# One kernel in another written order: single convolution steps, all periods written out, the chunks of x first in the load queue

## The chip, the cores and the metric

One Trainium2 chip, eight cores, one program on all of them. The metric is the device time of the slowest core in microseconds. Each core makes 128 of the 2 x 512 tokens and reads all weights itself.

## What is computed

A Mamba-2 block and a quantised feed-forward block, each with a residual and a layer norm behind it:

```python
h = x * rsqrt(mean(x * x) + EPS) * norm_w
gate, hBC, dt = split(h @ in_proj_w.T)            # 8192, 8192 + 1024 + 1024, 128
hBC = silu(causal_conv(hBC, conv_w, conv_b))      # 4 taps along the tokens
dt = softplus(dt + dt_bias); A = -exp(A_log)
# chunks of 128 tokens: decayed products C B^T within a chunk (Y_diag), states from past chunks (Y_off)
y = Y_diag + Y_off + Dp * hid
y = rmsnorm_by_group(y * silu(gate)) * gnorm_w
x = layernorm(x + x + y @ out_proj_w.T)           # the block's own residual and the outer one
f = (silu(x @ gate_proj) * (x @ up_proj)) @ down_proj   # int4-range weights, scale and zero per 128 rows
out = layernorm(x + f)
```

## The kernel before

A core takes a window of 512 tokens (four chunks), its own chunk the last. The 128 heads go in G = 8 groups of 16; a group is a *period*. Every float32 weight unit (128 x 1024) is loaded into a ring of five slots (`wst`), split into a bf16 high part by ACT (`split_unit`, `hi`, L1024) and a low part by POOL (`lo`, L2108) in a ring of eight (`wr`), and used in three bf16 matmuls per product (`three`, L479 to L481).

A period has 12 *items* of the input projection (`item(g, i)`): h0 to h3, B, C, h4, h5, g0, h6, h7, g1. An item is 12 matmuls of up to 512 columns into one PSUM bank. From item 12 on (of all groups) they alternate between two banks, so an item waits until the one two before it has left its bank. For g0 and g1 one ACT instruction frees the bank (`silu_gate`). For the other ten it is the convolution: ACT makes the first tap from the bank (`tap`, L1053), DVE adds the other three (`conv`, L1558), and the third frees the bank (`dve_conv`). Then `silu`, transposition into tokens on PE (`hid_tokens`, L604), weighting by the decays on DVE (`x2_weighted`, L1605), and the split by ACT and POOL (`x2_hi`, `x2_lo`).

Beside that run scores, decay exponents, products within a chunk (`masked`, `decay_logs`, `decays`, `m_scores`, `y_diag`), the states and what comes from them (`states`, `state_hi`, `state_lo`, `y_from_state`, `state_decayed`, `y_state_sum`, `gated`), and the output projection of the group before (`y_channels`, `y_hi`, `y_lo`, `project_out`, `add_out`). `zero_terms` (L1725 to L1730) and `scale_parts` (L1735 to L1739) are two chains of small DVE steps that prepare the feed-forward block. In it, `scale_rows(f)` spreads scales on PE (L740), `scaled(f)` multiplies on DVE (L1713), and `ffn_hi`, `ffn_lo` split.

The engines run in parallel and meet through semaphores only. The order on each engine is the order in which these functions are called, written by hand: period 0 and 1 as lists, periods 2 to 6 as one loop body in each engine's block, period 7 and the feed-forward block as lists again. DMAs all stand in SP's queue, where a wait holds up what is behind it.

Of the kernel before, what the change touches and what calls it, by code (L numbers as in the profile page):

```python
# [12 lines left out]
P = 128  # L13
# [111 lines left out]
def program(nc, ctx, x, w_in, w_dt, convp, gnorm, norm_w, dt_bias, a_log, d_skip, past_mask, w_out,  # L125
            wgu, sgu, wdn, sdn, zs_z, zs_s, out, acs_dram, b_dram, zsg_dram, zsd_dram, scale_dram):
    def sb(name, shape, dt=F32):
# [91 lines left out]
        dve_fill dve_mv dve_acc0 dve_ms0 dve_xn dve_h dve_u dve_chain dve_dt dve_a dve_b dve_w dve_acsp dve_bp dve_tap dve_conv dve_CB dve_M  # L219
# [80 lines left out]
    with nc.Block() as block:  # L300

        @block.sync
        def _(sp):
# [104 lines left out]
            load_unit(2)  # L408
            load_unit(3)
            load_conv()  # L410
            load_unit(5)
            load_a_log()
            load_unit(4)
            load_unit(6)
            load_past()
            load_unit(7)
            load_gnorm()
            load_unit(8)
            load_d_skip()
# [36 lines left out]
            load_zero_terms()  # L456
# [3 lines left out]
            load_ffn(11)  # L460
            load_ffn(10)
            load_ffn(12)
            load_ffn(13)
            load_ffn(15)
            load_ffn(14)
            load_ffn(19)
            load_ffn(16)
            load_ffn(17)
            load_ffn(18)
            load_ffn(20)  # L470
# [5 lines left out]
        def _(pe):  # L476
# [341 lines left out]

            x_channels(0)
# [3 lines left out]
            item(0, 0)  # L823
            steps(0)
# [3 lines left out]
            item(0, 1)  # L828
            item(0, 2)
# [11 lines left out]
            item(0, 11)  # L841
            item(1, 0)
            b_channels()
            item(1, 1)
            item(1, 2)
            item(1, 3)
            scores(0)
            hid_tokens(0, 2)
            item(1, 4)
            hid_tokens(0, 4)  # L850
            item(1, 5)
            hid_tokens(0, 5)
            item(1, 6)
            hid_tokens(0, 6)
            hid_tokens(0, 3)
            hid_tokens(0, 7)
            decay_logs(0, 0)
            decay_logs(0, 1)
            decay_logs(0, 2)
            item(1, 7)  # L860
            decay_logs(0, 3)
            item(1, 8)
            states(0, 0)
            item(1, 9)
            states(0, 1)
            item(1, 10)
            y_diag(0, 0)
            hid_tokens(1, 0)
            hid_tokens(1, 1)
            item(1, 11)  # L870
            y_diag(0, 1)
            y_from_state(0, 0)

            for s in range(2, G - 1):
                p, g, o = s, s - 1, s - 2
                item(p, 0)
                y_from_state(o, 1)
                item(p, 1)
                scores(g)
                hid_tokens(g, 2)  # L880
                item(p, 2)
                y_channels(o, 0)
                item(p, 3)
                decay_logs(g, 0)
                decay_logs(g, 1)
                decay_logs(g, 2)
                decay_logs(g, 3)
                hid_tokens(g, 4)
                item(p, 4)
                hid_tokens(g, 5)  # L890
                y_channels(o, 1)
                item(p, 5)
                project_out(o, 0)
                hid_tokens(g, 6)
                project_out(o, 1)
                states(g, 0)
                item(p, 6)
                item(p, 7)
                project_out(o, 2)
                hid_tokens(g, 3)  # L900
                hid_tokens(g, 7)
                y_from_state(g, 0)
                project_out(o, 3)
                item(p, 8)
                item(p, 9)
                item(p, 10)
                y_diag(g, 0)
                states(g, 1)
                hid_tokens(p, 0)
                hid_tokens(p, 1)  # L910
                item(p, 11)
                y_diag(g, 1)

            g5, g6, g7 = G - 3, G - 2, G - 1
            y_from_state(g5, 1)
            y_channels(g5, 0)
            hid_tokens(g6, 2)
            scores(g6)
            decay_logs(g6, 0)
            item(g7, 0)  # L920
            item(g7, 1)
            hid_tokens(g6, 4)
            hid_tokens(g6, 5)
            decay_logs(g6, 1)
            decay_logs(g6, 2)
            decay_logs(g6, 3)
            item(g7, 2)
            item(g7, 3)
            y_channels(g5, 1)
            project_out(g5, 0)  # L930
            project_out(g5, 1)
            item(g7, 4)
            hid_tokens(g6, 6)
            hid_tokens(g6, 3)
            states(g6, 0)
            item(g7, 5)
            item(g7, 6)
            item(g7, 7)
            hid_tokens(g6, 7)
            project_out(g5, 2)  # L940
            project_out(g5, 3)
            item(g7, 8)
            item(g7, 9)
            item(g7, 10)
            hid_tokens(g7, 0)
            hid_tokens(g7, 1)
            y_diag(g6, 0)
            y_from_state(g6, 0)
            states(g6, 1)
            scores(g7)  # L950
            item(g7, 11)
            y_from_state(g6, 1)
            y_diag(g6, 1)
            y_channels(g6, 0)
            decay_logs(g7, 0)
            decay_logs(g7, 1)
            hid_tokens(g7, 2)
            hid_tokens(g7, 4)
            scale_rows(4)
            decay_logs(g7, 2)  # L960
            hid_tokens(g7, 5)
            project_out(g6, 0)
            y_channels(g6, 1)
            scale_rows(5)
            project_out(g6, 1)
# [43 lines left out]
            gate_up(5)  # L1009
            scale_rows(20)  # L1010
            gate_up(6)
            down(4)
            down(5)
            down(6)

# [1432 lines left out]
```

## Time and profile before

| | us |
|---|---|
| median of 3 timed runs | 474.73 (474.66 to 474.81) |
| the profiled execution | 473.92 |
| its span on the slowest core (core 4) | 471.9 |
| spans of the eight cores | 467.0 to 471.9 |
| PE busy | 433.0 |
| DVE, ACT, POOL busy | 396.7, 381.1, 374.0 |

The span runs from the first to the last instruction of a core, and the 2 us around it belong to the execution. In a row of the timeline stand start, duration, engine, line, operation, out<-in, shapes and count; in brackets the idle time of the engine before it and what ended that. The granted clock (PEclk) is the share of TensorE's full speed, 1.00 for 2.4 GHz and 0.50 for 1.2 GHz. Busy time of PE overstates its work a little: the ends of matmuls are modelled and overlap with the next.

### The profile page before, as it was taken

The page shows a single profiled execution, that of the slowest core. Times are in us where ns is not written, and L with a number is a line of the kernel's source. Part 1 is how long each engine was busy: PE and PEld are TensorE (multiplying, and loading weights), DVE is VectorE, ACT ScalarE, POOL GpSimd, SP SyncE. Part 2 cuts the span into 40 slices and gives each one's busy share as a digit, 9 for nine tenths or more (in the row PEclk, how much of TensorE's full clock was granted, in tenths as well). Part 3 has the DMA queues.
Part 4 walks back from the last instruction along what each step waited for, and adds up shares of the span by engine and source line. Part 5 has one row for each costly group of instructions (what it writes and reads, how often), then busy time and mean ns, then how long its engine had stood idle before and what let it go on. Part 6 is the DMA issues. An engine that isn't in the chain of part 4 may idle for free. (4 is left out here: it accounts for less than half of the span.)

```text
span 471.9 us, 8606 instructions; the slowest of 8 cores (467.0 to 471.9 us)
## 1 busy us (share of the span) xinstructions
PE 433.0 (92%) x2867; PEld 238.5 (51%) x2914; DVE 396.7 (84%) x642; ACT 381.1 (81%) x612; POOL 374.0 (79%) x248
## 2 busy tenths in 40 slices
PE   0999888999999898999899999999999999779995
PEld 0645444555455454555355545554655454427763
DVE  2479899799998799899989777977897799886974
ACT  3699868999986996899689998999999899443442
POOL 5779878688999599959798799779999998951430
PEclk9999999999999999999899999999999999877999
DMA  8645742466639443654445446634654443323400
GB/s 224 211 149 175 238 111 80 154 174 199 168 102 266 136 141 130 226 177 130 140 176 131 142 158 222 178 99 152 212 172 148 132 129 101 130 86 113 185 27 22
DMA packets 24379, 71.33 MB, mean 151 GB/s; under 512 B 6147, under 2 KB 6957, under 8 KB 24336
## 3 DMA queue, kind: packets, MB, share of 16 engines
q1 hardware_dynamic: 24336, 70.78, 48.3%
q8 instruction: 24, 0.39, 0.3%
q14 instruction: 19, 0.16, 0.1%
HBM read 70.09 MB, written 0.67 MB: 150 GB/s over the span
## 5 line engine op out<-in xcount | busy, mean ns | idle before, releaser
L2108 POOL TENSOR_TENSOR wr<-wst,wr 128x1024 bf16<-128x1024 f32 x104 | 224.0, 2173 | 13.4 <-ACT wr L1024 13.4
L1558 DVE SCALAR_TENSOR_TENSOR hid<-bank,cparam,hid 128x511 f32<-128x511 f32 (+2 forms) x192 | 142.6, 746 | 21.9 <-ACT hid L1053 16.9
L1024 ACT ACTIVATE wr<-wst 128x1024 bf16<-128x1024 f32 x104 | 107.8, 1054 | 5.6 <-DMA wst<-w_in 3.6
L479 PE MATMUL bank<-hT,wr 128*128 128x512 bf16 (+1 forms) x297 | 106.4, 362 | 3.7 <-DVE hid L1558 2.3
L480 PE MATMUL bank<-hT,wr 128*128 128x512 bf16 (+1 forms) x299 | 107.1, 362 | 0.4
L481 PE MATMUL bank<-hT,wr 128*128 128x512 bf16 (+1 forms) x299 | 107.1, 362 | 0.3
L2124 POOL TENSOR_TENSOR x<-x2f,x 128x512 bf16<-128x512 f32 x48 | 56.4, 1181 | 28.7 <-ACT x L1126 28.7
L1053 ACT ACTIVATE hid<-bank,cparam 128x512 f32<-128x512 f32 x64 | 49.7, 776 | 11.7 <-PE bank L481 10.8
L479 PEld LDWEIGHTS bank<-hT,wr 128*128 128x128 bf16 x304 | 29.8, 98 | 35.5 <-DVE hid L1558 5.1
L481 PEld LDWEIGHTS bank<-hT,wr 128*128 128x128 bf16 x304 | 29.8, 98 | 32.1
L480 PEld LDWEIGHTS bank<-hT,wr 128*128 128x128 bf16 x304 | 29.8, 98 | 29.2 <-issue 0.2
L2115 POOL TENSOR_TENSOR mh<-mf,mh 128x512 bf16<-128x512 f32 x32 | 39.5, 1244 | 5.6 <-ACT mh L1114 5.6
L1060 ACT ACTIVATE hid<-hid 128x512 f32<-128x512 f32 x64 | 37.7, 626 | 0.5 <-DVE hid L1558 0.4
L604 PE MATMUL bank<-ident,hid 128*128 128x128 f32 x256 | 36.2, 274 | 1.4 <-DVE x2f L1605 1.4
L604 PEld LDWEIGHTS bank<-ident,hid 128*128 128x128 f32 x256 | 29.9, 141 | 9.1 <-issue 2.7
L1605 DVE TENSOR_TENSOR x2f<-bank,w_state 128x512 f32<-128x512 f32 x48 | 32.6, 682 | 0.8 <-POOL x L2124 0.4
L1126 ACT ACTIVATE x<-x2f 128x512 bf16<-128x512 f32 x48 | 29.7, 627 | 3.4 <-DVE x2f L1605 3.4
L479 PE MATMUL bank<-wr,hT 128*128 128x512 bf16 x63 | 24.5, 390 | 4.4 <-DVE hid L1558 4.4
L481 PE MATMUL bank<-wr,hT 128*128 128x512 bf16 x63 | 24.5, 389 | 0.2
L481 PE MATMUL bank<-wr,yhl 128*128 128x512 bf16 x63 | 24.4, 387 | 0.2
L480 PE MATMUL bank<-wr,hT 128*128 128x512 bf16 x61 | 23.9, 392 | 0.1
L480 PE MATMUL bank<-wr,yhl 128*128 128x512 bf16 x61 | 23.6, 388 | 0.3
(284 smaller groups left out, 954.4 us busy)
## 6 DMA issues: line engine op xcount, KB each, us to landing
wst<-w_in SPq DMA_DIRECT2D x72, 512.0 KB, 4.7
wst<-w_out SPq DMA_DIRECT2D x32, 512.0 KB, 4.3
fst<-wgu SPq DMA_DIRECT2D x8, 512.0 KB, 5.5
wst<-wgu SPq DMA_DIRECT2D x6, 512.0 KB, 5.3
fw<-sgu SPq DMA_DIRECT2D x4, 512.0 KB, 8.2
wst<-wdn SPq DMA_DIRECT2D x4, 512.0 KB, 5.0
fst<-wdn SPq DMA_DIRECT2D x3, 512.0 KB, 4.7
hid<-x SPq DMA_DIRECT2D x4, 256.0 KB, 5.6
```

What stands on the lines that cost most here:

```text
L479: pe.matmul(out_ap, a_hi, b_hi, start=first, stop=False)
L480: pe.matmul(out_ap, a_hi, b_lo, start=False, stop=False)
L481: return pe.matmul(out_ap, a_lo, b_hi, start=False, stop=last)
L604: mm = pe.transpose(token_bank("t", t)[:, i * P:(i + 1) * P], hid[:, g % 2, half * NB // 2 + i, c * P:(c + 1) * P], ident[:, :])
L1024: act.activation(wr[:, 0, n % RS, :], wst[:, r % RW, :], ACT.Copy).then_inc(S["act_Wh"], 1)
L1053: act.activation(o, src, ACT.Identity, bias=cparam[:, g, i, 4:5], scale=cparam[:, g, i, 3:4]).then_inc(S["act_tap"], 1)
L1060: act.activation(o, o, ACT.Silu).then_inc(S["act_hs"], 1)
L1558: dve.scalar_tensor_tensor(out=o, in0=src, scalar=cparam[:, g, i, 3 - d:4 - d], in1=o, op0=ALU.mult, op1=ALU.add).then_inc(S["dve_tap"] if ...
L1605: dve.tensor_tensor(heads(x2f[:, i % 2, :]), heads(token_bank("t", t)[:, :]), half_heads(wst8[:, c, :], g, half), ALU.mult).then_inc(S["dv ...
L2108: pool.tensor_tensor(wr[:, 1, n % RS, :], wst[:, RAW_AT["unit", n] % RW, :], wr[:, 0, n % RS, :], ALU.subtract).then_inc(S["pool_Wl"], 1)
L2115: pool.tensor_tensor(mh[:, 1, qs, :].rearrange("p h i -> p (h i)"), mf[:, q % 2, :], mh[:, 0, qs, :].rearrange("p h i -> p (h i)"), ALU.su ...
L2124: pool.tensor_tensor(x2[:, 1, c, hs], x2f[:, i % 2, :], x2[:, 0, c, hs], ALU.subtract).then_inc(S["pool_X2l"], 1)
```

## The change

No operation is added or taken away but for semaphores; all five queues are ordered anew.

- `conv(g, name)` becomes `conv(g, name, d)`, one of the three steps d = 1, 2, 3. Steps 1 and 2 get a semaphore each, and step d waits for step d - 1 of the same channel block, as before. Of the 160 places where a step follows on its own forerunner, 110 stay neighbours and 50 have other work between them: by group 11, 4, 6, 5, 3, 9, 7, 5.
- The loop over periods 2 to 6 is written out in every block, each period with an order of its own. Periods 0, 1, 7 and the feed-forward block are ordered anew too.
- SP loads the four chunks of x first, then `norm_w`; `w_dt` and `dt_bias` come later. At the end five feed-forward units and `load_ffn(10)` go ahead of `load_zero_terms`, which waits for a fill of POOL.

The diff, cut. First the load queue and the convolution:

```diff
             load_x(0)
-            load_w_dt()
             load_x(1)
-            load_dt_bias()
             load_x(2)
             load_x(3)
+            load_norm()
             load_unit(0)
-            load_norm()
             load_unit(1)
+            load_conv()
+            load_w_dt()
             load_unit(2)
+            load_dt_bias()
...
-            load_zero_terms()
             load_ffn(7)
             load_ffn(8)
             load_ffn(9)
             load_ffn(11)
+            load_ffn(13)
             load_ffn(10)
+            load_zero_terms()
...
-            def conv(g, name):
+            def conv(g, name, d):
...
-                dve.wait_ge(S["act_tap"], n + 1)
-                for d in range(1, 4):
-                    if d > 1:
-                        dve.wait_ge(S["dve_tap"], 2 * n + d - 1)
...
+                if d == 1:
+                    dve.wait_ge(S["act_tap"], n + 1)
+                else:
+                    dve.wait_ge(S["dve_tap1" if d == 2 else "dve_tap2"], n + 1)
...
+                dve.scalar_tensor_tensor(out=o, in0=src, scalar=cparam[:, g, i, 3 - d:4 - d], in1=o, op0=ALU.mult, op1=ALU.add
+                                         ).then_inc(S[("dve_tap1", "dve_tap2", "dve_conv")[d - 1]], 1)
```

The head on PE, ACT and DVE:

```diff
             item(0, 0)
+            item(0, 1)
+            item(0, 2)
             steps(0)
...
             split_unit(0)
-            w_dt_hi()
+            split_unit(1)
             h_hi(0)
...
             h_lo(3)
+            conv(0, "h0", 1)
+            conv(0, "h1", 1)
+            conv(0, "h0", 2)
+            conv(0, "h1", 2)
+            conv(0, "h0", 3)
+            conv(0, "h1", 3)
             dt_bias_added()
-            conv(0, "h0")
```

DVE: the two chains of small steps, in the loop before and written out now:

```diff
-                if 0 <= s - 1 < NE:
-                    scaled(s - 1)
-                if s == 3:
-                    zero_terms()
-                if s == 4:
-                    scale_parts()
-                mean_square(o)
-                conv(p, "h4")
-                conv(p, "h5")
...
+            conv(2, "h6", 2)
+            x2_weighted(2, 0)
+            conv(2, "h7", 1)
+            conv(2, "h6", 3)
+            scale_parts()
+            conv(2, "h7", 2)
+            conv(2, "h7", 3)
...
+            conv(3, "h7", 3)
+            y_diag_sum(2, 0)
+            state_decayed(2, 0)
+            zero_terms()
+            add_out(1)
+            x2_weighted(3, 0)
+            own(2, 1)
+            y_state_sum(2, 0)
+            gated(2, 0)
+            conv(4, "h0", 1)
```

PE between item 10 of period 2 and item 2 of period 4, as it is now:

```diff
+            item(2, 10)
+            hid_tokens(2, 0)
+            y_from_state(1, 0)
+            states(1, 1)
+            y_diag(1, 0)
+            hid_tokens(2, 1)
+            item(2, 11)
+            item(3, 0)
...
+            item(3, 11)
+            item(4, 0)
+            scores(3)
+            states(2, 1)
+            hid_tokens(3, 1)
+            hid_tokens(3, 2)
+            item(4, 1)
+            y_from_state(2, 1)
+            hid_tokens(3, 4)
+            y_channels(2, 0)
+            y_diag(2, 1)
+            decay_logs(3, 0)
+            decay_logs(3, 1)
+            item(4, 2)
```

The end of period 7 on DVE and PE:

```diff
+            conv(g7, "h6", 3)
+            x2_weighted(g7, 2)
+            conv(g7, "h7", 1)
...
+            state_lo(g7, 0)
             add_out(g6)
-            m_scores(g7, 3)
-            scaled(6)
-            scaled(7)
             own(g7, 1)
-            state_lo(g7, 0)
+            state_decayed(g7, 0)
+            y_diag_sum(g7, 0)
+            y_state_sum(g7, 0)
             state_lo(g7, 1)
-            y_diag_sum(g7, 0)
             y_diag_sum(g7, 1)
-            state_decayed(g7, 0)
+            gated(g7, 0)
             state_decayed(g7, 1)
-            y_state_sum(g7, 0)
             y_state_sum(g7, 1)
-            gated(g7, 0)
             gated(g7, 1)
...
             add_out(g7)
             x1_normed()
+            scaled(10)
+            x1_lo()
+            ffn_lo(6)
+            group_sums_lo(0, bT_[1])
+            ffn_lo(8)
             scaled(11)
...
+            y_diag(g7, 0)
+            y_from_state(g7, 0)
             states(g7, 1)
             scale_rows(8)
-            y_diag(g7, 0)
             y_diag(g7, 1)
-            y_from_state(g7, 0)
             y_from_state(g7, 1)
...
             x1_transposed()
-            scale_rows(12)
-            scale_rows(13)
             x1_sums()
             gate_up(0)
+            scale_rows(12)
             gate_up(1)
+            scale_rows(13)
```

## Rows read from the trace of the kernel before

**Rows 1.** The page, part 1: busy time, share, instructions

```profile
PE 433.0 (92%) x2867; PEld 238.5 (51%) x2914; DVE 396.7 (84%) x642; ACT 381.1 (81%) x612; POOL 374.0 (79%) x248
```

**Rows 2.** Busy time by stretches: busy of engines, granted clock, DMA share, GB/s

```profile
0.00:20.00 20.00, 7.41 (x43) 5.03 (x44) 6.62 (x17) 11.17 (x19) 11.85 (x17) 1.00 0.74 212
...
60.00:80.00 20.00, 17.37 (x105) 9.61 (x106) 18.70 (x29) 16.11 (x25) 16.31 (x11) 1.00 0.35 92
...
120.00:140.00 20.00, 19.89 (x120) 10.39 (x121) 19.63 (x25) 18.94 (x29) 19.56 (x17) 1.00 0.54 154
...
300.00:320.00 20.00, 19.84 (x110) 10.79 (x112) 17.41 (x34) 19.33 (x35) 15.16 (x10) 1.00 0.44 133
...
400.00:420.00 20.00, 16.70 (x106) 7.49 (x105) 17.88 (x32) 11.55 (x21) 17.36 (x10) 0.83 0.24 79
```

**Rows 3.** Waits of PE, 40 to 84 us: total, times, longest

```profile
PE bank L479 <- DVE hid L1558: 2.5, 3, 1.2
PE bank L479 <- DVE btmp L1558: 0.9, 1, 0.9
PE bank L480 <- DVE mf L1581: 0.8, 1, 0.8
```

**Rows 4.** Timeline of the head, ACT and DVE

```profile
10.05 0.63 ACT L1165 ACTIVATE gate<-hid 128x512 f32<-128x512 f32 x1 [0.41 <-DMA hid<-x]
...
14.58 2.42 ACT L1176 ACTIVATE hT<-bank,nw 128x512 bf16<-128x512 f32 x4 [1.66 <-PE bank L709]
...
19.72 0.79 ACT L1053 ACTIVATE hid<-bank,cparam 128x512 f32<-128x512 f32 x1
...
22.05 0.70 DVE L1778 TENSOR_TENSOR bank<-bank,dbias 128x512 f32<-128x512 f32 x1 [4.03 <-PE bank L481]
```

**Rows 5.** The chain of waits at full clock: start, duration, what

```profile
371.15 0.22 PE bank L480
```

**Rows 6.** Timeline of DVE: one conv, then an independent step

```profile
136.64 2.30 DVE L1558 SCALAR_TENSOR_TENSOR hid<-bank,cparam,hid 128x511 f32<-128x511 f32 x3
...
138.86 0.69 DVE L1637 TENSOR_TENSOR bank<-bank,yt 128x512 f32<-128x512 f32 x1
```

**Rows 7.** Timeline around 177 us, DVE and PE

```profile
173.65 2.27 DVE L1725 SCALAR_TENSOR_TENSOR zsc<-zq,zsc 128x168 f32<-128x168 int32 x1
...
177.07 0.33 DVE L1730 TENSOR_TENSOR zs_hl<-zsc,zs_hl 128x168 bf16<-128x168 f32 x1
...
179.75 0.39 PE L479 MATMUL bank<-wr,hT 128*128 128x512 bf16 x1 [1.62 <-DVE hid L1558]
```

**Rows 8.** Timeline around 226 us, POOL, DVE and PE

```profile
220.86 3.12 POOL L2108 TENSOR_TENSOR wr<-wst,wr 128x1024 bf16<-128x1024 f32 x1
...
221.91 2.18 DVE L1735 CAST ssp<-ssc 128x168 bf16<-128x168 f32 x1
...
225.99 0.25 DVE L1739 CAST ssp<-ssc 128x168 bf16<-128x168 f32 x1
...
228.58 0.39 PE L479 MATMUL bank<-wr,hT 128*128 128x512 bf16 x1 [1.98 <-DVE hid L1558]
```

**Rows 9.** Stretches of 5 us behind it, PE alone: busy, granted clock, DMA

```profile
225.00:230.00 5.00, 3.02 (x14) 0.94 0.34 109
230.00:235.00 5.00, 5.00 (x18) 0.72 0.44 145
```

**Rows 10.** Timeline around 388 us, DVE and PE

```profile
388.11 0.68 DVE L1605 TENSOR_TENSOR x2f<-bank,w_state 128x512 f32<-128x512 f32 x1
...
388.94 0.63 PE L604 MATMUL bank<-ident,hid 128*128 128x128 f32 x4 [0.94 <-DVE x2f L1605]
```

**Rows 11.** Timeline of the tail, ACT and DVE

```profile
404.65 0.60 ACT L1134 ACTIVATE sth<-bank 128x512 bf16<-128x512 f32 x1 [1.46 <-PE bank L481]
...
409.79 1.28 DVE L1671 TENSOR_TENSOR yt<-bank,gate 128x512 f32<-128x512 f32 x2
...
426.51 1.29 DVE L1713 TENSOR_TENSOR fst<-fst,bank 128x512 f32<-128x512 int32 x2 [0.62 <-PE bank L740]
```

More of the change, by code:

```diff
@@ L856, in _ @@
             hid_tokens(0, 7)
+            item(1, 6)
             decay_logs(0, 0)
@@ L870, in _ @@
-            item(1, 11)
+            item(2, 0)
             y_diag(0, 1)
[L872 to L912, printed above, removed]
@@ new lines, in _ @@
+            item(4, 6)
+            item(4, 7)
+            y_from_state(3, 0)
+            hid_tokens(3, 3)
+            project_out(2, 2)
+            project_out(2, 3)
+            item(4, 8)
+            hid_tokens(3, 6)
+            item(4, 9)
+            item(4, 10)
+            y_diag(3, 0)
+            hid_tokens(4, 0)
+            item(4, 11)
+            hid_tokens(3, 7)
+            item(g5, 0)
+            hid_tokens(4, 1)
+            hid_tokens(4, 2)
+            states(3, 1)
+            item(g5, 1)
@@ new lines, in _ @@
+            y_channels(3, 0)
+            scores(4)
+            y_from_state(3, 1)
+            y_diag(3, 1)
+            item(g5, 2)
+            decay_logs(4, 0)
+            hid_tokens(4, 4)
+            item(g5, 3)
+            y_channels(3, 1)
+            decay_logs(4, 1)
+            decay_logs(4, 2)
+            item(g5, 4)
+            project_out(3, 0)
+            hid_tokens(4, 5)
+            hid_tokens(4, 3)
+            decay_logs(4, 3)
+            states(4, 0)
+            project_out(3, 1)
@@ new lines, in _ @@
+            masked(2)
+            conv(3, "h3", 1)
+            conv(3, "h3", 2)
+            y_lo(1, 0)
+            conv(3, "h3", 3)
+            conv(3, "B", 1)
+            conv(3, "B", 2)
+            conv(3, "B", 3)
+            x2_weighted(2, 3)
+            conv(3, "C", 1)
+            y_diag_sum(1, 1)
+            conv(3, "C", 2)
+            y_state_sum(1, 1)
+            conv(3, "C", 3)
+            gated(1, 1)
+            m_scores(2, 0)
+            ffn_lo(0)
+            m_scores(2, 1)
@@ new lines, in _ @@
+            x2_weighted(2, 4)
+            y_lo(1, 1)
+            conv(3, "h4", 1)
+            m_scores(2, 2)
+            mean_square(1)
+            conv(3, "h4", 2)
+            conv(3, "h4", 3)
+            conv(3, "h5", 1)
+            conv(3, "h5", 2)
+            conv(3, "h5", 3)
+            x2_weighted(2, 5)
+            ffn_lo(1)
+            state_lo(2, 0)
+            scaled(2)
+            own(2, 0)
+            conv(3, "h6", 1)
+            conv(3, "h6", 2)
+            conv(3, "h6", 3)
```

1528 lines of the change are left out of this document (1113 added, 415 removed).

## The prediction

> **What bounds the kernel now.** I read the page first: TensorE (PE) is busy for 433 of 471.9 us, the vector engine (DVE), ScalarE (ACT) and GpSimd (POOL) for 374 to 397 [rows 1]. Then the busy time by stretches of 20 us [rows 2]. After the head PE is full in most of them (19.84 and 19.89 of 20), its work is the same before and after the change, and so the kernel can only get faster by losing idle time of PE. The question for each edit is therefore which idle piece of PE it touches. The view of waits of PE, and the rows that carry an idle time, give a short list: the head, in which PE has 7.41 us of work in 20 [rows 2], 4.2 us in three lines between 40 and 84 us [rows 3], 1.62 us at 179.75 and 1.98 us at 228.58 [rows 7, 8], 0.94 us at 388.94 [rows 10], and the tail, where 400:420 has 16.70 of 20 [rows 2]. The stretches between 240 and 380 us have next to none, as 300:320 shows: there the order of before already hides everything. No engine beside PE is a floor: POOL is the fullest with 19.56 of 20 at 120:140, but only 15.16 at 300:320 [rows 2], so it works in bursts and has room on average.
>
> The profiled execution took 473.92 us, 2.0 more than its span; the median of the three timed runs is 474.73, 0.8 above it. I sum against 473.92 and add the 0.8 at the end.
>
> **Head.** `w_dt` (256 KB) and the 64 KB of `dt_bias` were queued between the chunks of x; now the four chunks go first. The last chunk released its square only at 10.05 [rows 4]. 320 KB less ahead of it, at the 212 GB/s of the first 20 us [rows 2], is 1.5 us. From there the chain is square, inverse root, scaling, transposes, `h_hi(0)` at 14.58. But ACT now runs `split_unit(1)` ahead of `h_hi(0)`: it waits for the second weight unit and takes 1.05 us, which gives back part. Bounds: 3.4 us faster (the transposes then follow each chunk as it lands, and `split_unit(1)` finds its unit there) to 1 us slower (its unit comes late). I take -1.0, nearer to the byte count less the split.
>
> **Period 0 and 1 (40 to 84 us).** PE waits here for conv steps, since a bank is free only after the third, and DVE is busy 18.70 of 20 [rows 2, 3]. Two edits give DVE time back. First, `dt_bias_added` stood at its queue's head and made DVE idle for 4.03 us until 22.05, while the first tap was done at 20.5 (19.72 + 0.79) [rows 4]; six conv steps now stand ahead of it, so convs start some 2.1 us sooner. What is moved back with it, `steps` on PE, goes behind two items of 12 matmuls (5.2 us at 0.22 each [rows 5]); softplus, `log_decays` and the cumulated sums hang on it, and this is what may be late next. Second, the single steps. Three steps of one conv take 2.30 us, and the next, independent instruction starts 2.22 us after the first: with 0.75 for one, dependent steps start (2.30 - 0.75) / 2 = 0.78 us apart, an independent one 2.22 - 1.55 = 0.67 us after [rows 6]. So a pair taken apart saves 0.11 us. By the diff only 50 of 160 pairs are apart (110 stay neighbours), 15 of them in groups 0 and 1: 1.6 us there; the other 35 (3.9 us of DVE) lie beside a full PE and are worth nothing by themselves. Together 3.7 us of DVE time for 4.2 us of waits. Bounds: -4.2 and +1.0 (the later `steps`). I take -2.6, as not every wait is at a place where the gained time arrives.
> A rule speaks against the second edit: the Trainium skill, page "VectorE: DVE Perf Modes", section "The DRAIN you can't avoid", says that the next operation starts only when the pipeline has emptied and that a semaphore in between costs nothing more. By it taking steps apart saves nothing. The rows disagree with it here by the 0.11 us.
>
> **`zero_terms` and `scale_parts`.** Before, `zero_terms` (2.27 us for its first step, to 177.3) and `scale_parts` (221.91 to 226.2) stood straight ahead of the convs h4 and h5 of periods 3 and 4, and item 8 of the same period waited 1.62 and 1.98 us for them [rows 7, 8]. After the second the granted clock is 0.94 and 0.72 of full speed for 5 us each, 0.06 x 5 + 0.28 x 5 = 1.7 us of PE work lost at the lower level of 1.2 GHz [rows 9]. Sum 5.3 us. Period 2 shows what stays without them: `scaled(1)` stands at the same place, and the stretch 120:140 is full [rows 2]. Now `zero_terms` comes behind the last conv of period 3, where the items g1 and (4,0), (4,1) need no new conv: two items of 12 matmuls, nine of the states, seven for scores and y_from_state and three groups of transposes, about 9 us at 0.22 a matmul [rows 5], against 3.7 + six operations of 0.7 = 7.9 us on DVE; no cost taken, 1 us at most. `scale_parts` stands inside the conv h7 of period 2. From the end of item 10 DVE then needs 0.79 (tap) + 0.78 + 0.67 + 4.3 + 1.5 = 8.0 us to the bank's release; until item (3,0) wants it PE has 24 matmuls of 512 columns (5.2 us) and the short ones of y_diag and eight transposes (1.6 us): 1.2 us late. But its first step took 2.18 us beside a subtraction on POOL that ended at the same moment, and a copy of the same shape 0.25 us without POOL's [rows 8]; without that company it isn't late at all. So 0 to 1.2, I take 0.7. Net -4.6, bounds -5.3 and -3.0.
> The Trainium skill, page "SBUF — State Buffer", section "SBUF: two separate sides", has the cause: DVE and GpSimd share a port pair that one instruction holds alone. The trace agrees. By it the new places decide between the two lengths, which the bounds hold already.
>
> **End of period 7 (388 to 392 us).** `x2_weighted(7,2)` at 388.11 stood behind the state and gating steps of group 6, and PE waited 0.94 us for it [rows 10]. It now comes before the last conv, and `item(7,10)` and `(7,11)` cover more of the token work. -1.0, bounds -1.5 and 0.
>
> **Tail.** From `state_hi` of the last half (404.65) to the end of `gated` (409.79 + 1.28) are 6.4 us [rows 11], in which DVE makes eight steps for both halves. The new order does half 0 before `states(7,1)`; behind it stay 0.60 + 0.68 + 0.75 + 0.67 + 0.69 + 0.68 and latencies, 4.2 us. PE does 1.35 us of work earlier for that (y_diag and y_from_state of half 0), so -0.9; bounds -2.2 and 0. Before x1's low part DVE had `scaled(11)`, 1.29 us, which is gone from there [rows 11]: -1.2. Given back: two `scale_rows`, four matmuls of 0.22, move from PE's idle time into its full stretch (+0.9), and `ffn_lo(6)` gets ahead of the group sums (0.2 to 1.0). I take 0 for these, bounds -1.2 and +1.5. The DMA reorder (zero terms behind five loads) I cost at nothing: they are needed at 430 us and are issued some 15 us earlier.
>
> **What the new order may cost.** In periods 2 to 7, 35 step pairs have other work between them, and that work delays the bank's release by its own 0.6 to 3 us. PE notices only where it is already waiting. The trace can't show it; between 0 and +6, and +1.0 taken, since the stretches of before without any stall show slack.
>
> Sum: -1.0 - 2.6 - 4.6 - 1.0 - 0.9 + 0 + 1.0 = -9.1. 473.9 - 9.1 + 0.8 = 465.6.
>
> **Rivals.**
> - Only part comes (chance 0.22): the two removed stalls of periods 3 and 4 come back in part at `item(3,0)` and `item(4,2)`, and the front stays limited by DVE. 474.7 - 4.6 + 1 = about 471.
> - Nearly all visible stalls go (0.12): -3 head, -4.2, -5.3, -1.5, -1.5: 459 to 460. For it: 300:320 is full already with the loop's regular order [rows 2].
> - Taking steps apart saves nothing (0.10): the front term is -1.0 instead of -2.6, so 474.7 - 7.5 = 467.2. Against it: the 0.11 us of [rows 6]. The skill's rule above is this one.
> - No change (0.06): what PE gains early it waits for later, at weight units. POOL's 19.56 of 20 at 120:140 [rows 2] speaks for it, its 15.16 elsewhere against. 474.5.
> - Slower (0.10): the late bank releases. An operation of 0.7 us (mean) between steps stalls PE once its slack is used up. At 35 places that is 24.5 us at most; from about 14 places on (10 us) it eats the whole gain, and at 20 places the time is 474.7 - 9.1 - 1.0 + 14 = about 479. Against it: in the loop of before other steps stand between the convs of a period too, and 300:320 is full [rows 2].
>
> **How the numbers follow.** The forecast, 462.5 to 468.5, has 0.40. With the rivals: faster 0.40 + 0.22 + 0.12 + 0.10 = 0.84, within 0.2% (about 0.95 us, what a measurement of this kernel can tell from no change) 0.06, slower 0.10. The range 460.5 to 474.5 leaves out the slower case and about half of the case at 460, some 0.17.
>
> **What would show it.** Right: `h_hi(0)` near 13.6 us (before 14.58), waits of PE on `hid` conv steps under 4 us in all, none above 1.3 us near 180 and 229 us, granted clock 1.00 there, the second conv step of group 0 following another conv's at 0.67 us. Wrong: a wait before item (3,0) or (4,2) of over 1.5 us; many short waits on conv steps in 240 to 380 us; POOL as releaser of PE; DVE as late as before at 70 us. The forecast falls if new waits of PE sum to over 3 us in stretches that were full.

## The result and the profile after

The changed kernel takes 463.12 us (median of four runs, 460.67 to 463.58), the kernel before beside it 474.77. The ratio is 0.9736, interval 0.9702 to 0.977: 11.6 us faster, where 9.1 were forecast. Timed again in a later job it took 461.87 us, ratio 0.9716 (0.97 to 0.9731). The profiled execution took 463.58 us, with a span of 461.5 on its slowest core (core 1).

Part 1 of the page of the changed kernel, to be read beside [rows 1]:

```profile
PE 433.2 (94%) x2914; PEld 238.6 (52%) x2914; DVE 377.9 (82%) x642; ACT 379.0 (82%) x610; POOL 370.3 (80%) x248
```

PE's busy time reads as that of before (433.0), so most of the gain is idle time of PE. But 47 of before's 2914 matmul records are missing (2867 are there), which hides some 2 us of its busy time: an estimate from one such gap, in which 0.05 us stays open between two neighbours. So up to 2 us of the gain are busy time, which goes with a higher granted clock (1.00 instead of 0.98 at 160 to 240 us, and the tail, below). DVE's busy time fell by 18.8 us though it has the same 642 instructions; what that is worth comes below. ACT has 21 `ACT_TABLE_LOAD` instead of 23, though its calls are the same. The changed kernel's busy time of PE in some stretches: start and end, length, busy (count), granted clock, DMA share, GB/s.

```profile
0.00:20.00 20.00, 9.46 (x33) 1.00 0.82 241
...
40.00:100.00 60.00, 58.30 (x366) 1.00 0.62 182
...
160.00:240.00 80.00, 78.59 (x472) 1.00 0.50 161
240.00:360.00 120.00, 120.00 (x761) 1.00 0.49 157
...
400.00:461.50 61.50, 48.92 (x502) 0.92 0.32 103
```

Length less busy time is the idle time of PE. The same view of before, of a second profile of the changed kernel and of the kernel `merged3` (below) gives this ledger (us; a stretch holds not quite the same work in each, since the faster kernel is ahead, and the missing records put some 2 us too much into before's column):

| stretch | before | after | after, profiled again | after, steps joined (`merged3`) |
|---|---|---|---|---|
| 0 to 40 | 12.70 | 10.54 | 10.20 | 10.41 |
| 40 to 100 | 5.07 | 1.70 | 1.69 | 3.07 |
| 100 to 160 | 2.01 | 0.29 | 0.28 | 3.27 |
| 160 to 240 | 4.30 | 1.41 | 0.12 | 2.86 |
| 240 to 360 | 0.86 | 0.00 | 0.00 | 1.56 |
| 360 to the end | 13.95 | 14.38 | 12.65 | 13.49 |
| sum | 38.89 | 28.32 | 24.94 | 34.66 |

Between 40 and 360 us, 12.2 us of idle time became 3.4 (2.1 in the second profile). From 360 us on no idle time went in the first profile and 1.3 us in the second; what the clock gave there stands in the account below. Waits of PE in the changed kernel from 40 to 400 us (total, times, longest), beside [rows 3, 7, 8, 10]:

```profile
PE bank L604 <- DVE x2f L1977: 1.1, 1, 1.1
...
PE bank L479 <- DVE hid L1930: 0.6, 2, 0.3
```

The convolution (`hid`, L1930), for which PE waited 2.5 us in [rows 3] alone and 1.62 and 1.98 in [rows 7, 8], holds it up for 0.6 us in all. Head of the changed kernel, timeline, beside [rows 4]:

```profile
12.67 1.06 ACT L1168 ACTIVATE wr<-wst 128x1024 bf16<-128x1024 f32 x1 [0.86 <-DMA wst<-w_in]
13.64 2.40 ACT L1320 ACTIVATE hT<-bank,nw 128x512 bf16<-128x512 f32 x4
...
14.45 1.10 PE L493 MATMUL bank<-hT,wr 128*128 128x512 bf16 x2 [1.76 <-ACT hT L1320]
```

`h_hi(0)` starts at 13.64 instead of 14.58. The last transposes were done at 12.69 (9.87 + 2.82); then `split_unit(1)` on ACT, which had waited for its unit, still ran to 13.7, and PE waited 1.76 us for the first part of h behind it. In the tail x1 is normed 12.7 us sooner than before, which is more than the whole gain. Before:

```profile
424.15 0.55 DVE L1837 TENSOR_SCALAR acc<-acc,mvar,rstd 128x512 f32<-128x512 f32 x1 [0.67 <-POOL rstd L2223]
```

The changed kernel, DVE and PE:

```profile
411.40 0.55 DVE L2209 TENSOR_SCALAR acc<-acc,mvar,rstd 128x512 f32<-128x512 f32 x1 [0.66 <-POOL rstd L2899]
...
413.80 1.28 DVE L2085 TENSOR_TENSOR wst<-wst,bank 128x512 f32<-128x512 int32 x2 [1.85 <-DMA wst<-wdn]
415.00 0.68 DVE L2217 TENSOR_TENSOR x1T<-bank,x1T 128x512 bf16<-128x512 f32 x1
...
415.79 1.06 PE L815 MATMUL bank<-x1T,pick 128*96 128x128 bf16 x8 [3.13 <-issue]
```

`scaled(10)` waits 1.85 us for a late unit, and the low part of x1, for which PE waits, is queued behind it. In the second profile this wait is not there and PE waits 1.5 us at that place.

### The profile page after: what moved, and what is told of

Its sections match the earlier page's. It is cut to its first block, busy times and chain, and to the rows that moved or that the text cites. A ratio compares the mean times of both kernels' runs of the same rounds, so it can differ in the third digit from the quotient of the medians.

```text
span 461.5 us, 8651 instructions; the slowest of 8 cores (454.3 to 461.5 us)
## 1 busy us (share of the span) xinstructions
PE 433.2 (94%) x2914; PEld 238.6 (52%) x2914; DVE 377.9 (82%) x642; ACT 379.0 (82%) x610; POOL 370.3 (80%) x248
## 4 chain that ended last, share of the span: by engine, by line
PE 72%; DVE 8%; ACT 6%; issue 5%; POOL 5%; DMA 3%; SPq 1%; POOLq 0%; ACTq 0%; DVEq 0%
PE bank L479 20%; PE bank L481 20%; PE bank L480 20%; PE bank L604 4%; DMA wst<-w_in 3%; DVE hid L1930 3%; POOL wr L2784 3%; ACT wr L1168 2%; PE bank L740 2%; PE bank L579 1%; PE bank L658 1%; PE bank L493 1%; PE bank L497 1%; PE bank L500 1%; POOL x L2800 1%
## 5 line engine op out<-in xcount | busy, mean ns | idle before, releaser
L1930 DVE SCALAR_TENSOR_TENSOR hid<-bank,cparam,hid 128x511 f32<-128x511 f32 (+2 forms) x192 | 141.2, 745 | 23.3 <-ACT hid L1197 19.8
L1168 ACT ACTIVATE wr<-wst 128x1024 bf16<-128x1024 f32 x104 | 106.1, 1052 | 5.1 <-DMA wst<-w_in 3.8
L479 PE MATMUL bank<-hT,wr 128*128 128x512 bf16 (+1 forms) x304 | 108.9, 363 | 1.3 <-DVE hid L1930 0.6
L480 PE MATMUL bank<-hT,wr 128*128 128x512 bf16 (+1 forms) x304 | 109.0, 362 | 0.0
L481 PE MATMUL bank<-hT,wr 128*128 128x512 bf16 (+1 forms) x304 | 108.9, 362 | 0.0
L2791 POOL TENSOR_TENSOR mh<-mf,mh 128x512 bf16<-128x512 f32 x32 | 37.2, 1170 | 7.0 <-ACT mh L1258 6.9
L1953 DVE SCALAR_TENSOR_TENSOR mf<-bank,cbm 128x512 f32<-128x512 f32 x32 | 21.5, 683 | 4.0 <-ACT bank L1229 3.8
L479 PE MATMUL bank<-wr,yhl 128*128 128x512 bf16 x64 | 24.3, 379 | 0.5 <-DVE yhl L2058 0.5
```

The costliest lines, as they stand in the source:

```text
L479: pe.matmul(out_ap, a_hi, b_hi, start=first, stop=False)
L480: pe.matmul(out_ap, a_hi, b_lo, start=False, stop=False)
L481: return pe.matmul(out_ap, a_lo, b_hi, start=False, stop=last)
L1168: act.activation(wr[:, 0, n % RS, :], wst[:, r % RW, :], ACT.Copy).then_inc(S["act_Wh"], 1)
L1930: dve.scalar_tensor_tensor(out=o, in0=src, scalar=cparam[:, g, i, 3 - d:4 - d], in1=o, op0=ALU.mult, op1=ALU.add).then_inc(S[("dve_tap1", ...
L2791: pool.tensor_tensor(mh[:, 1, qs, :].rearrange("p h i -> p (h i)"), mf[:, q % 2, :], mh[:, 0, qs, :].rearrange("p h i -> p (h i)"), ALU.su ...
```

## Experiments

Each result is given with its ratio to the kernel before, run in the same job (before: 475.42 us for h2, h5, h7 and oldload; 475.84 for hfirst, dtb, zt and merged1; 475.16 for the repeated changed kernel, ztold, merged3 and best).

### Where in the order the gain lies: h2, h5, h7

The new order up to the start of period 2, 5 or 7, the old one behind it. The start of h7's difference from the changed kernel, on PE:

```diff
-            item(7, 0)
-            item(7, 1)
             y_channels(5, 0)
-            item(7, 2)
-            item(7, 3)
+            item(7, 0)
+            item(7, 1)
...
+            item(7, 2)
+            item(7, 3)
```

> The new load queue and the new order of periods 0 and 1 on all engines (conv steps single), then the old order for the rest. By my theory it brings the terms of the head and of the front, -1.0 and about -3 to -4, and keeps the two stalls of periods 3 and 4: 470 to 471 us. If the gain came from the later periods only (rival: the front stays limited by DVE) it is 473.5 or more; if the front carries most of the gain, under 468.

> The new order until period 5 begins, the old one from there. It adds the new places of zero_terms and scale_parts to the run before: by my theory 5 us less than that run, 464.5 to 466 us, since periods 5 and 6 had no idle PE to lose. If the written-out periods gain everywhere alike it stands half way, near 468.

> The new order until period 7 begins, the old one for period 7 and the feed-forward block. My theory: within 0.7 us of the run with the cut at period 5, and 1 to 2 us above the changed kernel, which is what the new end of period 7 and the tail bring. If the tail's new order was worth nothing, it equals the changed kernel (463).

Measured: h2 474.03 us, ratio 0.996 (0.9931 to 0.999); h5 475.94, 1.0019 (0.9998 to 1.0039); h7 469.42, 0.9868 (0.9838 to 0.9899). All three missed: h2 by 3 us, h5 by 10, and h7, which was to lie 1 to 2 us above the changed kernel and within 0.7 of h5, is 6.5 below h5 and 6 to 7 above the changed kernel by the ratios. A wait at the seam explains much of it. The timelines of h2, h5 and h7 have these rows:

```profile
102.52 0.39 PE L479 MATMUL bank<-hT,wr 128*128 128x512 bf16 x1 [1.73 <-DVE hid L1928]
```

```profile
240.29 0.21 PE L479 MATMUL bank<-hh,mh 128*128 128x64 bf16 x1 [6.00 <-POOL mh L2788]
```

```profile
331.25 1.12 PE L658 MATMUL bank<-ident,yt 128*128 128x128 f32 x4 [2.19 <-DVE yt L2041]
```

The new order leaves each engine at another distance from the others than the old one expects, so h5 waits 6.00 us for POOL where neither parent waits. Behind the wait of h5 the granted clock is 0.56 for 5 us, behind that of h7 0.66. With PE busy for 4.71 and 3.75 us in it, that is some 2.1 us more ((1 - 0.56) x 4.71) and 1.3 us. What can be read is what is away from the seams. h2 has waits of 0.32, 1.10 and 0.36 us between 57 and 71 us, where before has 0.53, 1.17 and 0.92 and then 0.44 and 0.83 at 74.5 and 82.0; the stalls near 180 and 229 us are still there (1.56 and 1.96 us). In h5 they are gone. h7 has the old tail and norms x1 at 418.7 us, the changed kernel at 411.4; of these 7.3 us some 3.5 are the seam (2.19 and 1.3), the rest goes with the new order of period 7. Parts of such an order can't be priced by cutting it across.

### The head: oldload, hfirst

oldload is the changed kernel with the old order of the first loads; hfirst is the changed kernel with one line of ACT moved:

```diff
             load_x(0)
+            load_w_dt()
             load_x(1)
+            load_dt_bias()
             load_x(2)
             load_x(3)
```

```diff
             split_unit(0)
-            split_unit(1)
             h_hi(0)
...
             h_hi(3)
+            split_unit(1)
```

> The changed kernel with the old order of the first loads (w_dt and dt_bias between the chunks of x). My theory: the new queue alone is worth 1.0 us, so 464 us. If split_unit(1) ahead of h_hi(0) sets the start anyway, the loss is what that unit's landing moves, 1.2 to 2 us, and the time 464.5 to 465; if the start is hidden by later waits, 463.

> The changed kernel with split_unit(1) of ScalarE behind h_hi(3) instead of ahead of h_hi(0). In the trace of the changed kernel the transposes of x are done at 11.8 us and h_hi(0) starts at 13.6 because the second weight unit lands at 12.65. My theory: the first item starts 1.7 us sooner and all of PE with it: 461.4 to 461.8 us. Rival: PE waits for DVE at 57 and 69 us and takes it back there: 462.6 to 463.1.

Measured: oldload 464.41 us, ratio 0.9761 (0.9746 to 0.9775); hfirst 461.16, 0.9684 (0.9659 to 0.9708). In oldload `h_hi(0)` starts at 16.2 us. Against the changed kernel's 0.9716 (0.97 to 0.9731) the load order is worth 0.0045 of 475 us, some 2 us; against its first ratio, 0.9736, it isn't told apart. hfirst's interval touches that of the changed kernel. But neither job has the changed kernel in it, and the same edit in `best` below measured no gain beside it, so it is not shown to help.

### dt_bias_added behind six conv steps: dtb

The kernel before, written out, with this one edit of the head, `steps` on PE two items later and the softplus on ACT to match:

```diff
             h_lo(3)
-            dt_bias_added()
             conv(0, "h0", 1)
...
             conv(0, "h1", 3)
+            dt_bias_added()
             conv(0, "h2", 1)
             conv(0, "h2", 2)
             conv(0, "h2", 3)
             steps_positive()
```

> The kernel before with one thing changed: dt_bias_added stands behind the six conv steps of h0 and h1, and the matmuls of steps() stand two items later, with softplus and steps_positive behind them. My theory: DVE starts its convs 2.1 us sooner and PE waits less between 40 and 84 us: 472 to 473 us. Rival: the later dt is late for the decays and gives it all back: 474.8 or more.

Measured: 475.04 us, ratio 0.9989 (0.9974 to 1.0003): nothing. DVE's timeline in dtb:

```profile
21.35 4.59 DVE L1928 SCALAR_TENSOR_TENSOR hid<-bank,cparam,hid 128x511 f32<-128x511 f32 x6 [2.52 <-ACT hid L1196]
28.08 0.70 DVE L2148 TENSOR_TENSOR bank<-bank,dbias 128x512 f32<-128x512 f32 x1 [2.14 <-PE bank L481]
...
38.87 2.31 DVE L1928 SCALAR_TENSOR_TENSOR hid<-bank,cparam,hid 128x511 f32<-128x511 f32 x3
```

The convs start 1.3 us sooner (before: 22.66), then DVE waits 2.14 us for the later `steps`, and the conv that starts here at 38.87 started at 38.70 before. So the time gained at the start is idle time a little later, before the waits that it was to shorten. That step of the forecast falls, in the order of before.

### The two small chains: zt, ztold

zt is the kernel before with the chains moved behind the last conv of their own period, and nothing else. ztold is the changed kernel with the chains at their old places:

```diff
-            zero_terms()
             mean_square(1)
...
             conv(3, "h7", 3)
+            zero_terms()
...
-            scale_parts()
             mean_square(2)
...
             conv(4, "h7", 3)
+            scale_parts()
```

```diff
             conv(2, "h6", 3)
-            scale_parts()
             conv(2, "h7", 2)
...
+            zero_terms()
             conv(3, "h4", 1)
...
             state_decayed(2, 0)
-            zero_terms()
...
+            scale_parts()
             conv(4, "h4", 1)
```

> The kernel before with one thing changed: zero_terms stands behind the last conv step of period 3 and scale_parts behind that of period 4, instead of ahead of the convs h4 and h5. My theory: the idle 1.62 and 1.98 us of PE and the 1.7 us of half clock behind the second go, -4.6 to -5.3: 469.5 to 470.2 us. Rival: DVE is as late at the new place and PE waits there (items g1 and the next period's first two don't cover 4 us): 473 to 474.8.

> The changed kernel once more, as the measure beside which the three others of this job are read. All theories expect 462.5 to 463.8 us, a ratio to before of 0.972 to 0.977, and the two chains zero_terms and scale_parts at the lengths of the first profile of it: 0.9 us (0.32 + 0.25 + 0.33) and 1.4 us (0.24 + 0.34 + 0.25 + 0.33 + 0.25) of DVE work.

> The changed kernel with the two chains of small DVE steps put back to their old places: zero_terms straight ahead of the first step of conv h4 in period 3, scale_parts ahead of that in period 4. Nothing else moves. Theory A (the place relative to POOL's work decides: at the old places POOL holds the port pair that they share, and one step takes 1.1 to 2.3 us instead of 0.3): zero_terms is 3 to 4 us long again and scale_parts 3.5 to 4.5, PE waits 1.5 to 2.2 us twice in periods 3 and 4 and TensorE's clock falls behind one of them, so the time is 3 to 5 us above the repeated changed kernel, 466 to 468. Theory B (the whole new order has given DVE so much slack that these chains are covered anywhere): within 0.7 us of the repeated one.

In zt only `zero_terms` is near the place that it has in the changed kernel; `scale_parts` stands behind the last conv of period 4, in the changed kernel inside period 2. Measured: zt 478.1 us, ratio 1.0045 (1.0026 to 1.0064), 0.45% above before; the repeated changed kernel 461.87, ratio 0.9716; ztold 467.19, ratio 0.9829 (0.9813 to 0.9845), 5.3 us above it. zt missed by 8 us. Its timeline, DVE and PE:

```profile
193.04 2.06 DVE L2098 CAST zs_hl<-zsc 128x168 bf16<-128x168 f32 x1
...
198.98 0.38 PE L479 MATMUL bank<-sth,cT 128*128 128x512 bf16 x1 [2.08 <-DVE sth L1997]
```

The conv waits near 180 and 229 us are gone, but PE waits 2.08 us here, behind `zero_terms`, and 2.84 at 248.66, behind `scale_parts`: now `state_lo` (`sth`) is queued behind each chain. A wait was exchanged for another. `zero_terms` is still 3.6 us long (192.63 to 196.30), with POOL at work beside it from 188.57 to 196.6. ztold shows the mechanism most plainly at `scale_parts`. POOL's timeline, then DVE's with the wait of PE behind it:

```profile
215.27 2.16 POOL L2781 TENSOR_TENSOR wr<-wst,wr 128x1024 bf16<-128x1024 f32 x1
217.40 1.24 POOL L2788 TENSOR_TENSOR mh<-mf,mh 128x512 bf16<-128x512 f32 x1
218.96 4.23 POOL L2781 TENSOR_TENSOR wr<-wst,wr 128x1024 bf16<-128x1024 f32 x2 [0.33 <-ACT wr L1167]
```

```profile
215.21 0.23 DVE L2105 CAST ssp<-ssc 128x168 bf16<-128x168 f32 x1
215.47 2.15 DVE L2106 TENSOR_TENSOR ssc<-ssc,ssp 128x168 f32<-128x168 f32 x1
217.66 1.08 DVE L2107 CAST ssp<-ssc 128x168 bf16<-128x168 f32 x1
218.78 0.33 DVE L2108 TENSOR_TENSOR ssc<-ssc,ssp 128x168 f32<-128x168 f32 x1
219.15 2.06 DVE L2109 CAST ssp<-ssc 128x168 bf16<-128x168 f32 x1
...
223.49 0.61 PE L479 MATMUL bank<-wr,hT 128*128 128x512 bf16 x1 [3.12 <-DVE hid L1928]
```

Each long step ends 0.1 to 0.2 us after a POOL instruction (217.43, 218.64 and, half of the group of two, 221.1), and the step that starts in POOL's gap at 218.64 to 218.96 takes 0.33 us. The chain is 6.0 us long; in the changed kernel it is 1.6:

```profile
135.49 0.24 DVE L2107 CAST ssp<-ssc 128x168 bf16<-128x168 f32 x1
135.76 0.34 DVE L2108 TENSOR_TENSOR ssc<-ssc,ssp 128x168 f32<-128x168 f32 x1
```

POOL's timeline of the changed kernel there:

```profile
132.62 2.13 POOL L2784 TENSOR_TENSOR wr<-wst,wr 128x1024 bf16<-128x1024 f32 x1
137.09 4.23 POOL L2784 TENSOR_TENSOR wr<-wst,wr 128x1024 bf16<-128x1024 f32 x2 [2.34 <-ACT wr L1168]
```

The chain lies wholly in POOL's gap from 134.75 to 137.09. `zero_terms` at 185.68 lies in a gap of 3.7 us before 186.35 (its last step starts at 186.32) and has 0.9 us of work instead of 3.7. Behind the 3.12 us wait of ztold the granted clock falls, as in [rows 9]:

```profile
220.00:225.00 5.00, 1.88 (x6) 0.85 0.50 150
225.00:230.00 5.00, 5.00 (x22) 0.81 0.61 206
```

The waits on conv steps between 40 and 400 us sum to 4.2 us, in the repeated changed kernel to 0.6; all idle time of PE from 160 to 240 us is 4.2 us against 0.1. With the clock, 0.15 x 1.88 + 0.19 x 5 = 1.2 us by the busy time of the two stretches, this is the 5.3 us. Theory A holds in time and in place, but for one of the two chains only: `zero_terms`, put back, is 2.3 us long, and PE waits 0.51 us behind it at 171.06, where 3 to 4 us and a wait of 1.5 to 2.2 were expected. Most of the loss is `scale_parts`.

### The three steps of a conv together again: merged1, merged3

The changed kernel, with the three steps of each conv side by side: merged1 at the place of the first step, merged3 at that of the third, which leaves each bank's release where it was in the order. One of the places of merged3:

```diff
+            x2_weighted(2, 0)
             conv(2, "h6", 1)
             conv(2, "h6", 2)
-            x2_weighted(2, 0)
-            conv(2, "h7", 1)
             conv(2, "h6", 3)
             scale_parts()
+            conv(2, "h7", 1)
             conv(2, "h7", 2)
             conv(2, "h7", 3)
```

> The changed kernel with the three steps of each conv one behind the other again, at the place of the first step; all else as changed. My theory: the 50 pairs cost 0.11 us each again, 5.5 us of DVE, of which PE feels the 1.6 us of groups 0 and 1 at most: 464 to 464.8 us. By the skill's rule that the pipe empties anyway: 463.1. If the places in between matter more than the 0.11 us, over 465.

> The changed kernel with the three steps of each convolution side by side on DVE again, this time at the place of the third step, so that each bank comes free in the same place of the order as in the changed kernel and the work that stood between the steps now stands ahead of them. Where all three stood at the place of the first step the time was 480.8. Theory A (the separation as such is worth only 0.11 us for a pair, 50 pairs or 5.5 us of DVE work of which most lies beside a full PE; what ruined the other kernel was work pushed behind the convolutions and beside POOL's bursts): 463.5 to 465.5, 0.5 to 2 us above the repeated changed kernel. Theory B (the places between the steps are what the order needs, early first steps and late third ones): more than 4 us above it, 467 or more, with new waits of PE on conv steps.

Measured: merged1 480.83 us, ratio 1.0119 (1.0096 to 1.0142); merged3 474.24, ratio 0.9977 (0.9963 to 0.9991), 12.4 us above the changed kernel of the same job. The expectation for merged1 missed by 16 us; for merged3 theory A missed by 9, and theory B holds. Waits of PE in merged3 from 40 to 400 us:

```profile
PE bank L479 <- DVE hid L1928: 5.6, 5, 2.2
PE bank L479 <- DVE btmp L1928: 2.2, 2, 1.7
...
```

All waits of this list sum to 12.3 us, against 3.4 in the repeated changed kernel; on conv steps 8.0 against 0.6. PE's busy time is 1.9 us more (437.0 against 435.1). These two are 10.8 of the 12.4 us. The busy time goes with a lower granted clock, but not all of that is the edit's: it is 0.69 at 390 to 395 us, and 0.73 at 15 to 20 us too, ahead of the first conv step, where the repeated changed kernel has 1.00. Timeline of merged3 around the longest one, DVE, POOL and PE:

```profile
137.92 6.43 POOL L2781 TENSOR_TENSOR wr<-wst,wr 128x1024 bf16<-128x1024 f32 x3 [2.35 <-ACT wr L1167]
138.22 2.06 DVE L2109 CAST ssp<-ssc 128x168 bf16<-128x168 f32 x1
...
142.56 0.39 PE L479 MATMUL bank<-hT,wr 128*128 128x512 bf16 x1 [2.15 <-DVE hid L1928]
```

Here `x2_weighted(2,0)` stands ahead of all three steps of h6. DVE is idle for 1.68 us before it (until 134.10, waiting for PE), where the repeated changed kernel makes the first two steps of h6 from 132.70 on, and so the chain starts 0.9 us later (136.93 against 136.06). POOL's burst starts at 137.92 (137.67 in the other, in which the chain ended 0.07 us ahead of it). The last step then falls under the burst and takes 2.06 us instead of 0.25. PE waits 2.15 us for the third step behind it. In merged1 the same chain misses the gap altogether, timeline of DVE and PE:

```profile
145.26 2.14 DVE L2105 CAST ssp<-ssc 128x168 bf16<-128x168 f32 x1
...
149.61 2.06 DVE L2107 CAST ssp<-ssc 128x168 bf16<-128x168 f32 x1
...
159.48 0.61 PE L479 MATMUL bank<-hT,wr 128*128 128x512 bf16 x1 [4.65 <-DVE hid L1928]
```

What follows: of the 12.4 us at most 5.5 can be saved DVE time by the forecast's price (50 pairs of 0.11 us), the other 6.9 or more are the freedom of place. Two limits of this reading: both kernels disturb an order that was made for single steps, and an order made for joined steps could be better than 474; and a part of the loss is the chain under POOL (8.0 us long in merged1, 1.8 us of stretched step in merged3).

### Both edits of the tail and the head: best

hfirst's edit, and on DVE:

```diff
-            scaled(10)
             x1_lo()
+            scaled(10)
```

> The changed kernel with two edits: ACT splits the second weight unit behind the high parts of h instead of ahead of them (alone 461.2, where the changed kernel was 463.1 in another job), and DVE makes the low part of x1 ahead of scaled(10), which in the profile waited 1.85 us for a late load with the tail behind it. Theory A (that wait is on the path that ends last): x1_sums idle under 2 us instead of 3.1, and 1 to 2 us below the kernel with the first edit alone, 459.3 to 460.5. Theory B (the late load is a matter of the single execution and of one core; the group's sums were waiting for something else on the others anyway): 461.0 to 461.6, the first edit alone. Against the repeated changed kernel the first edit should be worth 1.0 to 2.0 us, since the first item starts up to 1.8 us earlier on PE.

Measured: 461.73 us, ratio 0.9709 (0.9692 to 0.9726), against 461.87 for the changed kernel of the same job: no difference. `x1_sums` idles 1.46 us instead of 3.13, as theory A had it, but the repeated changed kernel has 1.5 there too without the edit: the late unit was an accident of one execution, as theory B has it (its time, 461.0 to 461.6, counts on the first edit, which gave nothing here). What the edit moves is then paid behind it: waits of PE in best have a line that the changed kernel has not,

```profile
PE bank L740 <- DVE wst L2083: 1.1, 2, 0.9
```

the spreading of scales on PE, which now waits for the later `scaled(10)`.

## Why the prediction was right, and where not

The time, 463.1, is 2.5 us under the forecast and inside its range. The ledger's order (gain up to 240 us, little behind) is the forecast one. But the sum came out near for reasons that were partly wrong, which is luck in part.

Cut at `state_hi` of the last half (404.65 us before, 396.97 and 395.37 in the two profiles of the changed kernel), the terms ahead of it summed to -8.2 and brought 7.7 and 9.3 us; the tail behind it was forecast at -0.9 and brought 2.7 and 2.6.

- **Head, -1.0: the start right, the worth too small.** 13.64 against 14.58, with `split_unit(1)` giving back part, as said. PE's idle time up to 40 us fell by 2.2 us (2.5 in the second profile). The transposes follow the chunks more closely (the first at 8.54 us, before 11.50), and the 0.60 and 0.19 us between the first matmuls of before are gone; oldload puts some 2 us on the load order, against one of the two ratios.
- **Period 0 and 1, -2.6: size near, cause wrong.** Idle time from 40 to 100 us fell by 3.4 us. The half that was put down to `dt_bias_added` is worth nothing (dtb). The failed step is "convs start some 2.1 us sooner" taken as DVE time gained at 70 us: in dtb the start moved, the work at 38.7 us didn't. In the changed kernel only the first step is sooner, at 20.09 us; the second in the queue is h1's, which waits for its tap until 22.62 (the row below; before started at 22.66). With the steps joined (merged3) 1.4 us of the 3.4 are lost again. The rest belongs to the new order of the other work, which no run takes apart. A candidate that the forecast passed over is the copy of `mv`, all in SBUF: 1.76 us at 63.57 before, just ahead of the two convs for which PE waits at 68 and 70 us, and 0.68 us at 59.64 now, in a gap of POOL.
- **Taking steps apart, 0.11 us a pair: the price right, the worth missed.** Five steps of two convs in turn take 3.37 us in the head, timeline of the changed kernel:

```profile
20.09 0.75 DVE L1930 SCALAR_TENSOR_TENSOR hid<-bank,cparam,hid 128x511 f32<-128x511 f32 x1 [3.02 <-ACT hid L1197]
22.62 3.37 DVE L1930 SCALAR_TENSOR_TENSOR hid<-bank,cparam,hid 128x511 f32<-128x511 f32 x5 [1.78 <-ACT hid L1197]
```

(3.37 - 0.75) / 4 = 0.66 us from start to start, where 0.67 was forecast and dependent ones have 0.78; the rival by which apart saves nothing falls. But the step that "the other 35 lie beside a full PE and are worth nothing by themselves" failed, and the +1.0 us for late bank releases did not come: waits on conv steps from 40 to 400 us sum to 0.6. Joining the pairs at the place of the third step costs 12.4 us. At the place shown above the open places let DVE do first steps while it would stand idle for 1.68 us, and keep the third ones on time.
- **`zero_terms` and `scale_parts`, -4.6: the size right, and its condition missed.** Idle time from 160 to 240 us fell by 2.9 us (4.2 in the second profile) and the 1.7 us of lower clock went (granted 1.00 there now), together 4.6 by the same reckoning as in the forecast; putting the chains back costs 5.3 us. The 0.7 us for `scale_parts`' new place was not paid, since it takes 1.6 us, not 4.3: the "without that company" that the text left as a possibility is what the order has. What the text missed is that moving the chains out of their old places isn't enough: in the old order, behind the last convs of their periods, it is a loss (zt, +0.45%). I costed the gain at `zero_terms`' new place by what PE has to do until the next conv, and didn't ask who else waits behind the chain on DVE; `state_lo` does. The terms of the sum aren't independent: this one is only there together with the rest of the order.
- **100 to 160 and 240 to 360 us: left out.** Another 1.7 and 0.9 us of idle time went, at stretches that I took as full or passed over; a wait of 1.3 us near 157 us stands in the trace of before and was not in my list:

```profile
157.28 0.82 PE L579 MATMUL bank<-mv,sbt 128*128 128x512 bf16 x3 [1.30 <-ACT btok L1094]
```

With the +1.0 that didn't come this is 3.6 us, more than the gap between 9.1 and 11.6; some of it can be the missing records of before.
- **End of period 7, -1.0: too much.** Two waits of 0.72 and 0.44 us stand near 380 us in place of the 0.94 of [rows 10] and one of 0.52 at 391.38.
- **Tail, -0.9 and 0: too small, and the clock left out.** From `state_hi` to the end of `gated` it is now 4.7 us instead of 6.4 (-1.7, forecast -2.2 with 1.35 us of work given back). From there to x1's norm it is 9.8 us (11.4 in the second profile) instead of 13.1, though PE's idle time in it fell by only 0.7: the granted clock in that stretch is 1.00 (0.85) instead of 0.76. The forecast had no term for this. Behind the norm the changed kernel is slower, 50.1 us (48.5) against 47.8; in the first profile PE waits 1.7 us of that for x1's low part, behind the late unit of `scaled(10)`. The two edits costed at 0 lie there.
- **The rivals.** "Nearly all stalls go" is what happened between 40 and 360 us; the time stayed above 460, as the idle time from 360 us on hardly fell (0 and 1.3 us). "No change" and "slower" are out. merged1, in which other work is late behind joined convs, is at 480.8, so an order of this kind can lose as much as that rival feared.

## What to carry to other kernels

In an order written by hand, small DVE steps with all operands in SBUF are to be placed in the gaps of GpSimd, which the timeline shows: there the five steps of `scale_parts` took 1.6 us, elsewhere up to 8. Cutting a long helper into single steps is to be judged by the places that it opens, not by the cycles that it saves, and moved steps must be costed against everything queued behind them: the places of two chains were worth 5.3 us in one order, and moving them out of the same old places cost 2 us in the other. PE's idle time is not the whole account: the granted clock behind a wait is to be read with it.

## What was not expected of the hardware

- DVE's busy time fell by 18.8 us with the same instructions. The groups of DVE instructions of the changed kernel (count | busy us, mean ns | idle before):

```profile
L2080 DVE TENSOR_TENSOR fst<-fst,fw 128x1024 f32<-128x1024 int32 x4 | 6.7, 1669 | 0.0
...
L2233 DVE TENSOR_TENSOR hf<-fsg,hf 128x256 bf16<-128x256 f32 x7 | 4.1, 589 | 1.9 <-ACT hf L1391 1.9
```

Before, the same two had means of 3046 and 969 ns, and `zsc` 2268 instead of 323. All groups that changed have their inputs in SBUF; the conv step, with one input in PSUM, has 745 ns (before 746). The Trainium skill, page "SBUF — State Buffer", section "SBUF: two separate sides", says that DVE instructions in a two-port mode, or with two inputs in SBUF against a GpSimd instruction that reads SBUF, share a port pair with GpSimd as an exclusive lock: whichever engine starts first holds it for its whole instruction, and the other one is blocked. The trace agrees: the DVE steps of ztold end 0.1 to 0.2 us after POOL's, and the conv step keeps its length.
- This saved busy time can be worth next to nothing. merged3 has 10.2 us less of it than before (386.5 against 396.7) and is 0.2% faster. Where DVE's time lies against PE's waits decides, not its sum.
- A gap is narrow: 0.9 us of delay, 0.6 against POOL's burst, took one step from 0.25 to 2.06 us (merged3). So small shifts of such an order can act in jumps, and h2, h5, h7, zt, merged1 and merged3 were each forecast wrong by 3 to 16 us from sums of durations. That jumps are the reason for all of them is argued, not shown.
